# Attention and experts on eight cores: values two steps later, quotients on GpSimd, four banks for the last projection groups

## The diff under test

The values now belong to steps i-2 and i-1 of iteration j, and the loop has one iteration more, with values alone. The copies to nb, the inverses and the quotients move back with them. The quotients are made by GpSimd, and a copy to nb waits for the quotient two before it. The adds to y are issued by GpSimd inside the loop in between. The "o" groups left after the loop go in turn through four banks (three halves of SC and PF), and ScalarE empties those with half 1.

```diff
@@ tile_groups: o groups become available one iteration later, the loop has one more iteration
-    for j in range(N_ST // 2):
+    for j in range(N_ST // 2 + 1):
...
-        for k in (i - 4, i - 3):
+        for k in (i - 6, i - 5):
             if hp == NPAIR - 1 and k >= 7 * PER_PAIR and is_last(k) and STEPS[k][1] % 2 == 1:
                 q = STEPS[k][1] // 2
                 todo += [("o", ts, half) for ts in range(4 * q, 4 * q + 4) for half in range(2)]
+    n_loop = len(order)
...
-BANK = {g: ((n + 1) % 2 if n < N_FRONT else 0) for n, g in enumerate(ORDER)}
+BANK = {g: (n + 1) % 2 if n < N_FRONT else 0 if n < N_LOOP else (2, 3, 4, 0)[(n - N_LOOP) % 4]
+        for n, g in enumerate(ORDER)}
 def on_act(g):
-    return g[0] == "v" and g[1] == 0
+    return g[0] == "v" and g[1] == 0 or g[0] == "o" and g[2] == 1 and PLACE[g] >= N_LOOP
+def before_in_bank(n):
+    same = [p for p in range(n) if BANK[ORDER[p]] == BANK[ORDER[n]]]
+    return same[-1] if same else -1
+def rows_done(j):
+    start = sum(N_QK[:j]) + sum(N_A[:j]) + sum(N_B[:j]) + sum(N_C[:j])
+    out, _ = finished(start, N_QK[j] + N_A[j] + N_B[j] + N_C[j])
+    return [g[1] for g in out if g[0] == "o" and g[2] == 1]
...
-    FB = [PF, PC]
+    FB = [PF[:], PC[:], SC[0][:, 0:512], SC[0][:, 512:1024], SC[1][:, 0:512]]
...
+    def pool_cat(g, m):
+        hp, q = divmod(m, 4)
+        g.wait_ge(s_rcp, m + 1)
+        o = hp * S + q * 512
+        g.tensor_tensor(cat[0:64, o:o + 512], nb[m % 2][0:64, 0:512], rcp[0:64, :], ALU.mult)
+        g.tensor_tensor(cat[64:128, o:o + 512], nb[m % 2][64:128, 512:1024], rcp[64:128, :], ALU.mult).then_inc(s_cat)
+        g.wait_ge(s_cat, m + 1)
+    def pool_add_y(g, ts):
+        for half in range(2):
+            gr = ("o", ts, half)
+            g.wait_ge(s_gea if on_act(gr) else s_gev, (EV_ACT if on_act(gr) else EV_DVE)[PLACE[gr]])
+        g.dma_start(y_h.ap()[ts * 128:(ts + 1) * 128, :], xr[ts % 4][:], accum_op=ALU.add
+                    ).then_inc(s_y0[ts % 4], 16)
...
@@ pool_prog
+            if i >= 5 and is_last(i - 5) and STEPS[i - 5][1] % 2 == 1:
+                pool_cat(g, LAST_N[i - 5] // 2 - 1)
...
+                for k in range(3):
+                    g.wait_ge(s_ga[k], 16 * (rows // 3))
             if i == 7 * PER_PAIR:
                 g.wait_ge(s_g, PLACE[("q", 7, 3)] + 1)
                 for b in range(4):
                     pool_w1(g, 0, b)
-        g.wait_ge(s_xy, 16 * NTS)
-        for ts in range(NTS):
-            if ts == 12:
+                g.wait_ge(s_xy, 16 * NTS)
+            if i % 2 == 0 and i >= 7 * PER_PAIR + 2:
+                for ts in rows_done(i // 2 - 1):
+                    pool_add_y(g, ts)
+        for ts in rows_done(N_ST // 2 - 1):
+            pool_add_y(g, ts)
+        pool_cat(g, 31)
+        added = [ts for j in range(N_ST // 2) for ts in rows_done(j)]
+        for ts in range(len(added), NTS):
+            if ts == max(12, len(added)):
                 g.wait_ge(s_cat, 32)
                 for b in range(4):
                     pool_w2(g, 0, b)
...
+            pool_add_y(g, ts)
@@ pe_group_mm
-                prev = place - 2 if place < N_FRONT else place - 1
-                if place == N_FRONT:
-                    prev = max(p for p in range(N_FRONT) if BANK[ORDER[p]] == 0)
+                prev = before_in_bank(place)
@@ pe_prog
-        for j in range(N_ST // 2):
+        for j in range(N_ST // 2 + 1):
             i = 2 * j
             pe_group_mm(t, N_QK[j])
             if i + 2 < N_ST:
                 pe_scores(t, i + 2)
                 pe_scores(t, i + 3)
             pe_group_mm(t, N_A[j])
-            pe_values(t, i)
+            if j:
+                pe_values(t, i - 2)
             pe_group_mm(t, N_B[j])
-            pe_values(t, i + 1)
+            if j:
+                pe_values(t, i - 1)
             pe_group_mm(t, N_C[j])
@@ act_prog
+    def act_o_out(a, gr):
+        ts = gr[1]
+        a.wait_ge(s_g, PLACE[gr] + 1)
+        if ts >= 4:
+            a.wait_ge(s_y0[ts % 4], 16 * (ts // 4))
+        a.activation(xr[ts % 4][:, 512:1024], FB[BANK[gr]], AF.Identity).then_inc(s_gea)
...
-            if i >= 2 and is_last(i - 2) and STEPS[i - 2][1] % 2 == 1:
-                act_inverse(a, LAST_N[i - 2] // 2 - 1)
+            if i >= 4 and is_last(i - 4) and STEPS[i - 4][1] % 2 == 1:
+                act_inverse(a, LAST_N[i - 4] // 2 - 1)
         act_inverse(a, 31)
+        for gr in ORDER[N_LOOP:]:
+            if on_act(gr):
+                act_o_out(a, gr)
@@ dve_acc, dve_cat (dve_cat is gone)
+        if m >= 2:
+            v.wait_ge(s_cat, m - 1)
         v.wait_ge(s_av, i + 1)
@@ dve_prog
-            dve_item(v, i)
-            if is_last(i):
-                dve_acc(v, i)
+            if i < N_ST:
+                dve_item(v, i)
+            if j and is_last(i - 2):
+                dve_acc(v, i - 2)
...
-            dve_item(v, i + 1)
-            if is_last(i + 1):
-                dve_acc(v, i + 1)
+            if i < N_ST:
+                dve_item(v, i + 1)
+            if j and is_last(i - 1):
+                dve_acc(v, i - 1)
...
-            for k in (i - 4, i - 3):
-                if k >= 0 and is_last(k) and STEPS[k][1] % 2 == 1:
-                    dve_cat(v, LAST_N[k] // 2 - 1)
```

More of the change, by code:

```diff
@@ L86, in tile_groups @@
     todo, done, at = [], set(order), [0]
-    n_qk, n_a, n_b, n_c = [[0] * (N_ST // 2) for _ in range(4)]
+    n_qk, n_a, n_b, n_c = [[0] * (N_ST // 2 + 1) for _ in range(4)]
     def pull(n):
@@ L109, in tile_groups @@
     pops = n_list = 0
-    for j in range(N_ST // 2):
+    for j in range(N_ST // 2 + 1):
         i = 2 * j
-        hp, qt, s = STEPS[i]
-        if i % PER_PAIR == 0:
+        hp = min(i // PER_PAIR, NPAIR - 1)
+        if i % PER_PAIR == 0 and i < N_ST:
             while todo and hp > 0:
                 n_qk[j] += pull(1)[0]
-            if hp < NPAIR - 1:
+            if i < 7 * PER_PAIR:
                 a = []
@@ L124, in tile_groups @@
                 tot = 8 * len(a)
-            cum, all_ = 0.0, sum(step_cost(k) for k in range(i, i + PER_PAIR))
+            cum, all_ = 0.0, sum(step_cost(k) for k in range(i, min(i + PER_PAIR, N_ST)))
             pops = 0
@@ L132, in tile_groups @@
                 pops += m
-        cum += step_cost(i) + step_cost(i + 1)
+        cum += sum(step_cost(k) for k in (i, i + 1) if k < N_ST)
         if j == (N_LOG + 4) // 2 + 1:
@@ L145, in tile_groups @@
         n_a[j], end = pull(min(2, want))
-        if not end or is_last(i):
+        if not end or (i >= 2 and is_last(i - 2)):
             n_b[j], end = pull(want - n_a[j])
@@ L153, in tile_groups @@
         for k in (i, i + 1):
-            for kb, _ in blocks_of(k):
-                assert ("v", hp // 4, kb) in done
-        for k in (i - 4, i - 3):
+            if k < N_ST:
+                assert all(("v", STEPS[k][0] // 4, kb) in done for kb, _ in blocks_of(k))
+        for k in (i - 6, i - 5):
             if hp == NPAIR - 1 and k >= 7 * PER_PAIR and is_last(k) and STEPS[k][1] % 2 == 1:
@@ L164, in tile_groups @@
         pull(1)
-    return order, size, n_front, n_qk, n_a, n_b, n_c
-ORDER, SIZE, N_FRONT, N_QK, N_A, N_B, N_C = tile_groups()
+    return order, size, n_front, n_loop, n_qk, n_a, n_b, n_c
+ORDER, SIZE, N_FRONT, N_LOOP, N_QK, N_A, N_B, N_C = tile_groups()
 PLACE = {g: n for n, g in enumerate(ORDER)}
-BANK = {g: ((n + 1) % 2 if n < N_FRONT else 0) for n, g in enumerate(ORDER)}
+BANK = {g: (n + 1) % 2 if n < N_FRONT else 0 if n < N_LOOP else (2, 3, 4, 0)[(n - N_LOOP) % 4]
+        for n, g in enumerate(ORDER)}
 def on_act(g):
-    return g[0] == "v" and g[1] == 0
+    return g[0] == "v" and g[1] == 0 or g[0] == "o" and g[2] == 1 and PLACE[g] >= N_LOOP
+def before_in_bank(n):
+    same = [p for p in range(n) if BANK[ORDER[p]] == BANK[ORDER[n]]]
+    return same[-1] if same else -1
 EV_ACT = np.cumsum([on_act(g) for g in ORDER]).tolist()
@@ L649, in pool_prog @@
                     pool_w2(g, 0, b)
-            g.wait_ge(s_gev, EV_DVE[PLACE[("o", ts, 1)]])
-            g.dma_start(y_h.ap()[ts * 128:(ts + 1) * 128, :], xr[ts % 4][:], accum_op=ALU.add
-                        ).then_inc(s_y0[ts % 4], 16)
+            pool_add_y(g, ts)
         g.wait_ge(s_hidx, 1)
@@ L711, in pe_group_mm @@
                     rhs = xn_fm[:, dc * S + tt * 512:dc * S + (tt + 1) * 512]
-                m = t.matmul(FB[b][:], lhs, rhs, start=(dc == 0), stop=(dc == NDC - 1))
+                m = t.matmul(FB[b], lhs, rhs, start=(dc == 0), stop=(dc == NDC - 1))
                 if dc == NDC - 1:
@@ L793, in pe_ffn @@
                     elif i == 3:
-                        t.wait_ge(s_gev, EV_DVE[-1])
+                        last = max(p for p in range(len(ORDER)) if BANK[ORDER[p]] == 0)
+                        t.wait_ge(s_gea if on_act(ORDER[last]) else s_gev,
+                                  (EV_ACT if on_act(ORDER[last]) else EV_DVE)[last])
                     elif i == 2:
@@ L807, in pe_ffn @@
```

(23 more changed lines are left out.)

## The computation

```python
xn = _layernorm(x, axis=-1)
x = x + attn(xn, w_qkv, w_out) + ffn(xn, w1, b1, w2, b2, wr, br)

def attn(x, w_qkv, w_out):
    qkv = einsum('bse,fe->bsf', x, w_qkv).reshape(B, S, 3, H, D).transpose(2, 0, 3, 1, 4)
    q, k, v = qkv[0], qkv[1], qkv[2]
    scores = where(causal, einsum('bhqd,bhkd->bhqk', q, k) / sqrt(D), -1e30)
    out = einsum('bhqk,bhkd->bhqd', softmax(scores, axis=-1), v)
    return einsum('bse,fe->bsf', out.transpose(0, 2, 1, 3).reshape(B, S, E), w_out)

def ffn(xf, ...):
    topk_vals, topk_idx = top_k(xf @ wr + br, 2)
    gates = softmax(topk_vals)
    h = gelu(einsum('nd,edh->enh', xf, w1) + b1)
    y = einsum('enh,ehd->end', h, w2) + b2
    c = einsum('eh,ehd->ed', gelu(b1), w2) + b2
    return einsum('nk,nkd->nd', gates, y[chosen] - c[chosen] + c.sum(axis=0))
```

## Where the time went without the edit

| what | value |
|---|---|
| time, median of 3 runs | 1594.5 us (1592.99 to 1595.75) |
| the profiled execution's own time, and its span | 1596.05 us, 1594.5 us |
| TensorE busy | 1433.5 us, 90% |
| VectorE, ScalarE, GpSimd busy | 485.9, 595.7, 241.2 us |
| mean granted TensorE clock, slowest core | 0.974 |
| exponentials (L888) | 288, mean 1063 ns |
| quotient (L1129), one of two | 0.69 us |
| adds of xr to y, 512 KB each, issue to landing | 6.4 us (median of 16) |
| TensorE waiting for the copied sum (L765 on nb) | 15.5 us, 23 times |
| 390 to 440 us: TensorE, ScalarE busy | 41.39, 40.88 us of 50, 46 instructions on ScalarE |
| 540 to 590 us: DMA share | 0.51, at 76 GB/s |

### One profiled run, no edit

One profiled execution on the slowest core, in us unless ns is written; L12 is line 12 of the kernel. 1 busy time (PEld: TensorE's weight loads), 2 busy tenths in 40 slices (PEclk: granted clock), 3 DMA queues, 4 the chain that ended last, 5 costly groups with the idle time before them and its releaser, 6 DMA issues.

```text
span 1594.5 us, 24057 instructions; the slowest of 8 cores (1585.4 to 1594.5 us)
## 1 busy us (share of the span) xinstructions
PE 1433.5 (90%) x8904; PEld 766.8 (48%) x8904; DVE 485.9 (30%) x829; ACT 595.7 (37%) x836; POOL 241.2 (15%) x239
## 2 busy tenths in 40 slices
PE   4888888877878966999999999999999999999994
PEld 2444444434444423645645645645645645645641
DVE  4467777657343321011032011042011042010041
ACT  3467776665878611411411401401401402402400
POOL 4100000000100112200034110034110044000043
PEclk9999999988999989999999999999999999999997
DMA  9721121043823859971969995969994879934167
GB/s 258 204 82 40 41 54 40 2 120 107 146 40 42 128 81 130 172 109 28 148 101 159 166 147 72 145 103 162 168 148 69 132 114 160 157 46 69 38 101 126
DMA packets 112773, 173.70 MB, mean 109 GB/s; under 512 B 42632, under 2 KB 75528, under 8 KB 111888
## 3 DMA queue, kind: packets, MB, share of 16 engines
q0 software_dynamic: 67760, 131.09, 52.3%
q1 hardware_dynamic: 44896, 41.01, 11.9%
HBM read 191.96 MB, written 54.54 MB: 155 GB/s over the span
## 4 chain that ended last, share of the span: by engine, by line
PE 85%; DVE 6%; issue 4%; DVEq 2%; DMA 1%; ACT 1%; ACTq 0%; POOL 0%; SPq 0%; POOLq 0%
PE SC L822 28%; PE SC L799 15%; PE PF L712 13%; PE PC L799 7%; PE PF L799 7%; PE PC L765 7%; PE SC L740 4%; PE SC L818 2%; PE PC L712 1%; DMA xt<-x 1%; DVE nb L1121 1%; DVE xr L1101 1%; DVE p L1114 1%; DVEq L964 1%; DVEq L953 1%
## 5 line engine op out<-in xcount | busy, mean ns | idle before, releaser
L822 PE MATMUL SC<-w2b,h_sb 128*128 128x512 bf16 x2048 | 443.4, 379 | 0.0
L888 ACT ACTIVATE p<-SC,cneg 128x1024 bf16<-128x1024 f32 (+1 forms) x288 | 288.7, 1063 | 108.7 <-PE SC L740 106.7
L822 PEld LDWEIGHTS SC<-w2b,h_sb 128*128 128x128 bf16 x2048 | 199.7, 98 | 243.0 <-issue 3.3
L915 ACT ACTIVATE h_sb<-SC,b_sb 128x364 bf16<-128x364 f32 (+1 forms) x192 | 107.9, 562 | 539.1 <-PE SC L799 538.5
L799 PE MATMUL SC<-xg,w1b 128*128 128x364 bf16 (+1 forms) x1536 | 251.6, 317 | 0.0
L765 PE MATMUL PC<-p,v_sb 128*128 128x256 bf16 (+1 forms) x1152 | 172.4, 274 | 64.9 <-DVE p L1114 44.4
L799 PEld LDWEIGHTS SC<-xg,w1b 128*128 128x128 bf16 x1536 | 150.1, 98 | 86.8
L765 PEld LDWEIGHTS PC<-p,v_sb 128*128 128x128 bf16 x1152 | 109.5, 100 | 149.5 <-issue 99.8
L712 PE MATMUL PF<-xn_fm,wp 128*128 128x512 bf16 x480 | 144.7, 401 | 15.8 <-ACT v_sb L869 6.0
L799 PE MATMUL PC<-xg,w1b 128*128 128x364 bf16 (+1 forms) x768 | 133.7, 317 | 0.0
L799 PE MATMUL PF<-xg,w1b 128*128 128x364 bf16 (+1 forms) x768 | 133.7, 317 | 0.0
(11 more groups left out here) (154 smaller groups left out, 952.0 us busy)
## 6 DMA issues: line engine op xcount, KB each, us to landing
w1b<-w POOLq DMA_DIRECT2D x32, 1024.0 KB, 13.2
w2b<-w POOLq DMA_DIRECT2D x32, 1024.0 KB, 23.2
xt<-x SPq DMA_DIRECT2D x16, 512.0 KB, 21.8
xl<-x SPq DMA_DIRECT2D x16, 512.0 KB, 3.3
y<-x SPq DMA_DIRECT2D x16, 512.0 KB, 4.5
y<-xr POOLq DMA_DIRECT2D x16, 512.0 KB, 6.4
wp<-wqk POOLq DMA_DIRECT2D x8, 512.0 KB, 6.4
xn_tm<-xnb POOLq DMA_DIRECT2D x16, 256.0 KB, 8.9
```

What stands on the lines that cost most here:

```text
L822: m = t.matmul(pt[:, half * 512:(half + 1) * 512], h_sb[:, hc * CAP + tt * 128:hc * CAP + (tt + 1) * 128], w, start=(hc == 0), stop=(hc == ...
L888: a.activation(p_sb[i % 4][:].rearrange("p (h c) -> p h c", h=2)[:, :, 0:n], SC[i % 3][:].rearrange("p (h c) -> p h c", h=2)[:, :, 0:n], A ...
L915: a.activation(h_sb[:, hc * CAP + st.at[k]:hc * CAP + st.at[k] + st.chunks[k]], PH[i % 4][:, 0:st.chunks[k]], AF.Gelu, bias=b1_sb[:, col:c ...
```

## A guess before measuring

The prediction took TensorE to bound the kernel. Its terms, -22 - 4 + 2 - 20 + 10 = -34, less 4 for the transfers, gave -30 us: 1565 us, range 1548 to 1584.

## On the chip

Change in run time: -1.6%.

The changed kernel takes 1569.08 us (median of four runs) against 1593.84 us for the kernel before; the ratio is 0.984, with a 95% interval of 0.9821 to 0.986, so some 25 us less. One of the changed kernel's four runs took 1790.0 us, with cores 0 to 3 at a granted clock of 0.82 to 0.84; times from here on are medians of the runs without such a lower clock on one half of the chip, for the changed kernel 1568.7 us.

The account below looks back on a forecast made before the run.

Parts of the forecast that it names:

- the end: End of the output projection, before the expert layer: 22 us less from four banks, 3 to 5 less from quotients, about 2 back.
- the lag: Attention loop: values two steps later hide much of TensorE's 44.4 us mask and 15.5 us sum waits; counted as 20 us.
- the turns of the one bank: Output projection's end: matmuls wait while VectorE empties one bank; four banks cut 56.3 us to 34, 22 us less.
- the last quotients: Output projection's end: its first group waited for these on VectorE; removing that wait saves a further 3 to 5 us.
- The extra iteration of the loop: One more iteration of the attention loop, predicted to give back about 2 us of the gain.
- the transfers: DMA transfers of the adds into y at the output projection's end; an allowance making the gain 4 us smaller.
- The ring: Attention loop: with four probability buffers, exponential i+2 waits for values i-2; 2.6 us an iteration, some 70 iterations lose 10 us.
- GpSimd's slower products: Attention loop: quotient products on GpSimd are slower than VectorE's 0.7 us, but mostly hidden; no term in the sum.

## Looking back

### Why the prediction was right in its total and wrong in its loop

The main cause of the measured outcome is the end of the output projection, eighteen groups of eight matmuls each: with four banks and two engines emptying them, TensorE no longer waits between groups. From the last exponential to the first expert matmul the median core fell from 64.0 to 37.8 us, 26.2 less. That change alone, put into the kernel before, gave 1567.2 us against 1568.7 for the whole change, and the whole change without it gave 1593.9, a ratio of 1.0001 to the kernel before. In the attention loop the later values (the lag) saved waits, and too few probability buffers cost as much again.

- **The end, predicted as 22 us for the turns of the one bank (fill, empty, fill again), 4 for the last quotients, and 2 back: right.** It gained 26.2 us. The turns were worth 23.5 : with one bank and no wait behind quotients, eighteen groups took 54.6 us, with four banks 31.1. The rows behind the 22 were misread, though: the 56.3 us before held seventeen groups and not eighteen, three of them at half the clock. And a group costs 1.73 us, not 1.9, without any matmul being shorter. The matmuls start 0.216 us apart and last 0.379 us each in both kernels, so eight of them end 1.89 us after the first began; a group that follows at once starts before that end. The timeline of the changed kernel shows such a group with the same 1.89 us as a lone one:

```profile
573.03 1.89 PE L750 MATMUL PF<-wo_sb,cat 128*128 128x512 bf16 x8
```

  The extra iteration of the loop costs 1.4 us (37.8 against 36.4 us with the new end alone), where 2 were predicted.
- **The last quotients, 3 to 5 us more: right in size, but four banks alone earned it.** Before, TensorE idled 3.06 us behind them, and the group after that ran at half the clock, on two cores three groups. The eighteen groups took 57.5 to 57.8 us on six cores, some 3 more than the 54.6 of one bank without this wait, and 61.1 on the two slowest. (With one bank and the quotients on GpSimd the whole end took 62.4 us, 1.6 less than 64.0 and not 3, as the extra iteration is in it.) With four banks the wait is gone wherever the quotients are made: with them back on VectorE the end took the same 37.8 us.
- **4 us less for the transfers: wrong.** The adds into y took longer to land, 11.1 us against 6.4 (issues of the DMA, changed kernel: KB each, median us to landing):

```profile
y<-xr POOLq DMA_DIRECT2D x16, 512.0 KB, 11.1
```

  but four buffers at 3.45 us a row tile (two groups) allow 13.8, and TensorE was busy 30.8 of 31 us.
- **The lag hides 20 us of waits: the mechanism was right, the size too small.** With six probability buffers in place of four, the lagged loop takes 444.7 us against 476.4 before: the lag, with the quotients on GpSimd, is worth 31.7 us. How much of that the place of the quotients makes with six buffers was not measured; with four it was about 4 us. Six buffers without the lag left the profiled loop at 476.4 us, so the buffers by themselves give nothing there.
- **The ring gives 10 us back: the step that failed.** With four buffers and the lag, an exponential waits for the values of four steps before, these stand in TensorE's order behind new scores, and the scores wait for an earlier exponential to free their tile. The prediction named this ring and sized one turn at 2.6 us; the trace shows a turn of 2.72 us. It then charged only the later pairs, against a pace that it took as 2.4 to 2.6 us an iteration. In truth these pairs took 2.9 to 3.0 us an iteration before (53.8 and 52.3 us for 18), longer than a turn, and still lost. An average hides the cost: before, 34 of 143 iterations took under 2.2 us and made up for those over 4 us; under the ring 3 did, with six buffers 40. The price has to be measured against the pace that the lag would have allowed, in every pair. From 444.7 to 477.1 us it is 32.4 us: 14.5 in pairs 0 to 3 and the rest in pairs 4 to 7. The inverse sums are one place where slack is missing: three instructions of 0.63 us on ScalarE, 1.9 us in each of four places of a pair, come between two turns. As an estimate from these rows, 18 turns of 2.72 us and four such inverses make 49.0 + 7.6 = 56.6 us, near the 55.1 us of pair 6, whose median iteration took 2.73. In pairs 1 to 3 the median iteration took 3.15 to 3.21 us, and what fills the rest of it is not shown.
- **GpSimd's slower products, mostly hidden: right, and better than that.** With the quotients back on VectorE the kernel took 1572.7 us against 1568.7, 4.0 more, and the loop 4.1 more.

In sum the prediction had -26 + 2 + 4 = -20 us at the end and -10 in the loop; the runs showed -26 at the end and +0.7 in the loop. That the predicted 1565 us lay only 4 us under the measured 1569 was partly luck: the ring cost 22 us more than said and the lag saved 12 more, and the end gained 6 more, 4 of them the allowance for transfers that was not needed.

### What to carry to other kernels

Before moving a consumer later in a software pipeline, count the buffers between it and its producer: a lag of two steps with no more buffers closes a ring, here exponential to scores to values to the exponential two steps on, and hands the saved waits back. Price such a ring against the pace the kernel would reach without it, in every stage and not only where the engine was busiest before. An average pace above the length of a turn does not clear the ring: it takes away the short iterations that make up for the long ones. Where one bank is filled and emptied in turns, a turn took 3.11 us here and a group with four banks 1.73, and this was the whole gain of the change; an experiment that makes it alone shows at once what the rest of a change is worth.

### What the runs showed of the hardware

GpSimd and VectorE slow each other where both read SBUF. With the quotients on GpSimd, 11 of 64 masks took over 0.45 us, up to 1.47, each beside a quotient; with them on VectorE none took more than 0.427. The other way round, 13 of GpSimd's 64 quotients took over 1.3 us, up to 1.81, each beside a mask or a logit product of VectorE. The timeline of the changed kernel shows one such mask, which began under a quotient (start us, us, engine, line, work):

```profile
435.30 1.27 POOL L597 TENSOR_TENSOR cat<-nb,rcp 64x512 bf16<-64x512 f32 x1
...
435.74 1.11 DVE L1169 TENSOR_TENSOR p<-p,tri_bf 128x512 bf16<-128x512 bf16 x1 [2.43 <-ACT p L940]
```

The mask ends 0.28 us after the quotient and is 0.69 us longer than its median. The Trainium skill, "SBUF — State Buffer", section "Who interferes with whom", says that a VectorE instruction with two SBUF inputs contends with a GpSimd instruction that reads SBUF, and that the order of issue decides who blocks. This trace agrees, by the 1.11 us above. A mask that waited for the whole quotient would have ended 0.42 us after it, and this one ended after 0.28.

The quotient itself (the rows are of the quotients in the changed kernel, and then in the kernel before; ns min/median/max) takes 1258 ns on GpSimd and 677 on VectorE, 1.86 times as long:

```profile
L596 POOL TENSOR_TENSOR cat<-nb,rcp x32: 1253/1258/1810, 94.7 to 571.4; 64x512 bf16<-64x512 f32 x32
```

```profile
L1128 DVE TENSOR_TENSOR cat<-nb,rcp x32: 620/677/684, 97.6 to 570.1; 64x512 bf16<-64x512 f32 x32
```

The Trainium skill, "GPSIMD Engine Reference", section "3.1 Elementwise — side-by-side cycle accounting", gives 1.96 times for a two-input sum of 2048 elements in f32; the product here, of 512 elements and with a bf16 result, shows somewhat less.

TensorE's matmuls of 512 columns started 0.216 us apart and lasted 0.379 us each at a granted clock of 1.00, so eight that follow others without a wait add 1.73 us, and eight alone take 1.90 from first start to last end. In the profiled execution of the kernel before, the granted clock fell to half (1.2 GHz) on every core near the end of the 3.06 us in which TensorE waited for the last quotients. It stayed there for one group of eight matmuls on six cores and for three groups on two, and the matmuls then started 0.427 us apart. That this wait caused the fall is not shown by a run of its own; in the seven other profiled executions, without this wait, the granted clock of the stretch was 1.00.
